# Routing the last token group ahead of the early expert tiles in a two-layer attention and mixture-of-experts kernel

## The chip, the cores and the metric

The kernel runs on one core of one Trainium2 chip (trn2). The metric is the device time of one execution in microseconds (us), less is better. The engines are TensorE (PE in the rows; PEld is its weight load), VectorE (DVE), ScalarE (ACT), GpSimd (POOL) and SyncE (SP), which here only issues DMAs.

## The reference, cut to what matters

Two layers, each cross-attention and then a mixture of experts, each behind a layer normalisation and added to the residual `x` of 16 x 128 tokens by 128 features. The change touches only the last block:

```python
def _L1_ffn_ref(x, Wg, W1, W2, W3):
    xt = x.reshape(B * S, D)
    scores = xt @ Wg.T                                   # 8 experts
    topk_scores, topk_idx = jax.lax.top_k(scores, 2)
    gate = jax.nn.silu(jnp.einsum('td,ehd->teh', xt, W1))
    up = jnp.einsum('td,ehd->teh', xt, W2)
    y = jnp.einsum('teh,edh->ted', gate * up, W3)
    onehot = jax.nn.one_hot(topk_idx, E, dtype=x.dtype)
    w = jnp.einsum('tke,tk->te', onehot, topk_scores)
    return jnp.einsum('te,ted->td', w, y).reshape(B, S, D)
...
x = x + _L1_ffn_ref(_layernorm(x, axis=-1), L1_ffn_Wg, L1_ffn_W1, L1_ffn_W2, L1_ffn_W3)
```

Each token goes to 2 of 8 experts. The kernel computes only these pairs.

## The kernel before, in words

The 2048 tokens are handled in four groups of 512 (`NG` = 4). In the second layer, attention is one software-pipelined loop over the groups. While group g is in attention, group g-1 is normalised (`norm_stats`, `norm_power`, `norm_scale`, `norm_turn`, `norm_copy`), its 8 logits per token are computed (`logits_tensor`), and it is routed (`route_vector`, five steps: copy the logits out of PSUM, `max`, `max_index`, casts, one-hot masks), counted (`count_vector`), ranked within its experts by three matmul groups (`ranks_tensor`) and given slots (`places_vector`). GpSimd then scatters its normalised rows to these slots in DRAM (`dispatch_pool`, L510, two indirect DMAs for each of four pieces of 128 tokens).

The last group has no attention behind it, so its normalisation and routing lie in the sparse stage, whose functions are `sparse_tensor`, `sparse_scalar`, `sparse_vector`, `sparse_pool` and `sparse_sync`. This stage computes tiles of 256 gathered rows that all have one expert. There are `NT` = 23 tiles: `EARLY` = 5 early ones, which hold only rows of the first three groups, and 18 others, which may hold rows of the last group too. `plan_vector` (L528 to L555) works out expert and start slot of each tile: `plan_vector(v, 0)` for the five, in attention's last steps, `plan_vector(v, 1)` for the 18.

A tile i has three hidden blocks j = 3i to 3i+2 (`nb` = 3):
- `turn_rows(i)` (PE, L1532) transposes its gathered rows into bank 6, `x_high` (ACT, L1594) and `x_low` (DVE, L1641) split them into a high and a low part. Bank 6 holds one tile's rows, so `turn_rows(i+1)` waits for `x_low(i)`.
- `up(j)` (PE, L678 to L680, six matmuls of 256 columns), `silu` (ACT, L1600), `multiply` (DVE, L1655), `high` (ACT, L1607), `low` (DVE, L1662), and `down(j)` (PE, L1557 to L1559), which runs three blocks behind `up` (`LAG` = 3). `up(j)` needs `multiply(j-3)`, and `down(j)` needs `low(j)`.
- `copy_out`, `turn_out` (L1565), `ready` (L1617), `aim` (DVE, L1648), and GpSimd's scatter of the result to `picked` (L1521).

The order of work on each engine is written out by hand. What sets it around the change:
- The loops of PE, ACT and DVE run over `X.parts`, first (0, 5), then (5, 23). Pieces for the last group are hung on fixed j of the first part.
- SyncE's queue (`sparse_sync`) is a fixed order of waits and fetches: weights 0 and 1; wait for the early dispatch; rows of tiles 0 to 4; weights 2 to 4; wait for the second plan; weights 5, 6, 7, 8, where weight i waits until tile i-5 has left its buffer (`h_used` at 3, 6, 9, 12); then the wait for the last group's dispatch (`dispatched`); then rows of tiles 5 to 8; then row i and weight i in turn from 9 on. A weight fetch is 1088 KB (L1481), a row fetch 130 KB (L1488).
- GpSimd's queue (`sparse_pool`): eight dispatches of the third group, `norm_power` (L317), eight dispatches of the last group, and then, two for each tile in order, the scatters of the results.

```python
for i in range(WBUFS, WBUFS + 4):
    fetch_weights(i)
sp.wait_ge(dispatched, 32 * BPG)
for i in range(EARLY, WBUFS + 4):
    fetch_rows(i)
for i in range(WBUFS + 4, NT):
    fetch_rows(i)
    fetch_weights(i)
```

Behind the last tile, SyncE waits for all scatters, reads `picked` back, VectorE adds the two weighted results of each token to `x` (L1696), and four DMAs write the output.

Of the kernel before, what the change touches and what calls it, by code (L numbers as in the profile page):

```python
# [50 lines left out]
NG = TOK // GROUP  # L51
# [145 lines left out]
def build(nc, a, out):  # L197
# [5 lines left out]
    with ExitStack() as ctx:  # L203
# [126 lines left out]
        def norm_turn(pe, phase, g):  # L330
            turns = norm_turns(phase, g)
            until(pe, turns.read, turns.before(("norm", phase, g)))
            pe.wait_ge(xn_ready, NORM_NO[phase, g] + 1)
            for b in range(BPG):
                ins = pe.transpose(turns.psum[:, tile(b)], xn[:, row(g * BPG + b)], ident[:, :])
            ins.then_inc(turns.filled, 1)
# [42 lines left out]
        def logits_tensor(pe, r):  # L379
            l, t0, nt = ROUTES[r]  # L380
            last = 2 * l + 1, (t0 + nt) // BPG - 1
            turns = norm_turns(*last)
            pe.wait_ge(turns.read, turns.done(("norm",) + last))
            until(pe, bank7.read, bank7.before(("logits", r)))
            for i in range(nt):
                ins = pe.matmul(bank[7][:, i * E:(i + 1) * E], xt[:, tile(t0 + i)], gw[l][:, :], start=True, stop=True)
            ins.then_inc(bank7.filled, 1)
# [1138 lines left out]
        def sparse_tensor(pe, X):  # L1526

            def turn_rows(i):
                pe.wait_ge(X.rows_got[i % ROWBUFS], 16 * (i // ROWBUFS + 1))
                until(pe, X.x_split, i)  # L1530
                for r in range(RPP):
                    ins = pe.transpose(bank[6][:, tile(r)], X.rows[i % ROWBUFS][:, row(r)], ident[:, :])  # L1532
                ins.then_inc(X.x_turned, 1)

            def up(j):
                i, hb = divmod(j, X.nb)
                width, c = X.width(hb), slice(hb * 128, hb * 128 + X.width(hb))
                if hb == 0:
                    pe.wait_ge(X.x_split, i + 1)
                    pe.wait_ge(X.w_got[i % WBUFS], 16 * (i // WBUFS + 1))  # L1540
                until(pe, X.multiplied, j - 2)
                for k, w in enumerate(("in", "up")):
                    ins = three(pe, bank[j % 3][0:width, k * SPARSE_T:(k + 1) * SPARSE_T], X.w(i, 0, w, c), X.w(i, 1, w, c),
                                X.x_hi[i % 3][:, :], X.x_lo[i % 3][:, :])
                ins.then_inc(X.h_ps, 1)

            def down(j):
                i, hb = divmod(j, X.nb)
                width, c = X.width(hb), tile(hb)
                ps = bank[4 + i % 2][:, 0:SPARSE_T]  # L1550
                if hb == 0:
                    until(pe, X.out_copied, i - 1)
                pe.wait_ge(X.hi_done, j + 1)
                pe.wait_ge(X.lo_done, j + 1)
                hi, lo = X.w(i, 0, "out", c, width), X.w(i, 1, "out", c, width)
                hh, hl = X.h_hi[j % RING][0:width, :], X.h_lo[j % RING][0:width, :]
                pe.matmul(ps, lo, hh, start=(hb == 0), stop=False)  # L1557
                pe.matmul(ps, hi, hl, start=False, stop=False)
                pe.matmul(ps, hi, hh, start=False, stop=(hb == X.nb - 1)).then_inc(X.h_used, 1)  # L1559

            def turn_out(i):
                pe.wait_ge(X.out_copied, i + 1)
                until(pe, X.out_ready, i)
                for r in range(RPP):
                    ins = pe.transpose(bank[3][:, tile(r)], X.out_t[i % 2][:, tile(r)], ident[:, :])  # L1565
                ins.then_inc(X.out_turned, 1)

            for turns in (bank2, bank3, bank6):
                pe.wait_ge(turns.read, len(turns.order))
            for i0, i1 in X.parts:  # L1570
                turn_rows(i0)
                turn_rows(i0 + 1)
                for j in range(X.nb * i0, X.nb * i1 + LAG + 2):
                    if j < X.nb * i1:
                        up(j)
                    if X.nb * i0 <= j - LAG < X.nb * i1:
                        down(j - LAG)
                    if j % X.nb == 0 and j // X.nb + 2 < i1:
                        turn_rows(j // X.nb + 2)
                    if j - 7 >= X.nb * i0 and (j - 7) % X.nb == 0:  # L1580
                        turn_out((j - 7) // X.nb)
                    if j == 1:
                        norm_turn(pe, 3, NG - 1)
                    if j == 3:
                        logits_tensor(pe, NG)
                    if j == 7:
                        ranks_tensor(pe, NG)

        def sparse_scalar(act, X):

            def x_high(i):
                act.wait_ge(X.x_turned, i + 1)
                until(act, X.h_ps, X.nb * (i - 2))
                act.activation(X.x_hi[i % 3][:, :], bank[6][:, 0:SPARSE_T], ACT.Copy).then_inc(X.x_high, 1)  # L1594

            def silu(j):
                width = X.width(j % X.nb)
                act.wait_ge(X.h_ps, j + 1)
                until(act, X.multiplied, j - 3)
                act.activation(X.act[j % RING][0:width, :], bank[j % 3][0:width, 0:SPARSE_T],  # L1600
                               ACT.Silu).then_inc(X.acted, 1)

            def high(j):
                width, r = X.width(j % X.nb), j % RING
                act.wait_ge(X.multiplied, j + 1)
                until(act, X.h_used, j - 3)
                act.activation(X.h_hi[r][0:width, :], X.h[r][0:width, :], ACT.Copy).then_inc(X.hi_done, 1)  # L1607

            def copy_out(i):
                act.wait_ge(X.h_used, X.nb * (i + 1))  # L1610
                until(act, X.out_turned, i - 1)
                act.activation(X.out_t[i % 2][:, :], bank[4 + i % 2][:, 0:SPARSE_T], ACT.Copy).then_inc(X.out_copied, 1)

            def ready(i):
                act.wait_ge(X.out_turned, i + 1)
                until(act, X.sent[i % OUTS], 16 * RPP * (i // OUTS))
                act.activation(X.out[i % OUTS][:, :], bank[3][:, 0:SPARSE_T], ACT.Copy).then_inc(X.out_ready, 1)  # L1617

            for i0, i1 in X.parts:
                x_high(i0)  # L1620
                x_high(i0 + 1)
                for j in range(X.nb * i0, X.nb * i1 + LAG + 3):
                    if j < X.nb * i1:
                        silu(j)
                    if X.nb * i0 < j <= X.nb * i1:
                        high(j - 1)
                    if j % X.nb == 1 and j // X.nb + 2 < i1:
                        x_high(j // X.nb + 2)
                    if j % X.nb == 0 and X.nb * i0 <= j - 6 < X.nb * i1:
                        copy_out((j - 6) // X.nb)  # L1630
                    if j % X.nb == 2 and X.nb * i0 <= j - 8 < X.nb * i1:
                        ready((j - 8) // X.nb)
                    if j == 2:
                        norm_copy(act, 3, NG - 1)

        def sparse_vector(v, X):

# [25 lines left out]
                                ALU.subtract).then_inc(X.lo_done, 1)  # L1663

            norm_stats(v, 3, NG - 1)
            x_low(0)
            norm_scale(v, 3, NG - 1)
            x_low(1)
            for i0, i1 in X.parts:
                if i0:  # L1670
                    x_low(i0)
                    x_low(i0 + 1)
                for j in range(X.nb * i0, X.nb * i1 + 1):
                    if j < X.nb * i1:
                        multiply(j)
                    if j > X.nb * i0:
                        low(j - 1)
                    if j % X.nb == 1 and j // X.nb + 2 < i1:
                        x_low(j // X.nb + 2)
                    if j % X.nb == 2:  # L1680
                        aim(j // X.nb)
                    if j == 4:
                        for step in range(3):
                            route_vector(v, NG, step)
                    if j == 5:
                        for step in (3, 4):
                            route_vector(v, NG, step)
                        count_vector(v, NG)
                    if j == 8:
                        places_vector(v, NG)  # L1690
                        plan_vector(v, 1)
            for g in range(NG):
                v.wait_ge(picked_in[g], 16)
# [193 lines left out]
```

## Time and profile before

| what | value |
|---|---|
| median of 3 runs | 827.23 us |
| lowest, highest | 825.7, 831.07 us |
| the profiled execution's own time | 829.22 us |
| its span | 827.4 us |
| mean granted TensorE clock | 0.959 of full |
| busy over the span: PE, DVE, ACT, POOL | 86%, 71%, 65%, 46% |

The profile is of one execution. Its span runs from its first to its last instruction; the 1.8 us between span and time lie around it. All times in rows are us from the span's start unless marked ns. The granted clock is 1.00 at 2.4 GHz and 0.50 at 1.2 GHz. The sparse stage begins at about 685 us.

### The profile page before, as it was taken

How to read it: one execution, taken by the hardware profiler on the slowest of the kernel's cores; microseconds unless marked ns; L12 is line 12 of the kernel's file. 1: busy time of each engine (PE TensorE's matmuls, PEld its weight loads, DVE VectorE, ACT ScalarE, POOL GpSimd, SP SyncE). 2: the span in 40 equal slices, each digit the busy share in tenths (PEclk: the TensorE clock that was granted, in tenths of full speed). 3: DMA queues.
4: the chain of work that ended last, by engine and by line, in shares of the span. 5: the costliest groups of instructions: out<-in, count | busy, mean ns of one | idle time of the engine just before them, and what ended most of it. 6: DMA issues, size and time to landing. Idle time of an engine off the chain costs nothing.

```text
span 827.4 us, 15594 instructions
## 1 busy us (share of the span) xinstructions
PE 708.6 (86%) x4446; PEld 531.6 (64%) x4446; DVE 586.0 (71%) x1430; ACT 536.2 (65%) x1707; POOL 382.3 (46%) x356
## 2 busy tenths in 40 slices
PE   4697988888899999999998999989999986769970
PEld 2244545444767777778686767767778766659970
DVE  4769596876578878877887775786785654737654
ACT  1685655757467888898786876665676723437760
POOL 4687566653023333331401584678636340435451
PEclk9999999999999999999999999999999997979995
DMA  5000999000312222201200043233100026479934
GB/s 166 1 1 2 154 165 128 1 2 1 103 53 105 77 77 76 75 23 54 105 0 2 1 138 109 82 112 125 61 2 27 2 73 250 150 265 336 361 116 152
DMA packets 42267, 77.20 MB, mean 93 GB/s; under 512 B 5548, under 2 KB 32432, under 8 KB 37328
## 3 DMA queue, kind: packets, MB, share of 16 engines
q1 hardware_dynamic: 39696, 72.06, 29.6%
q0 software_dynamic: 2496, 4.24, 1.5%
q8 instruction: 35, 0.57, 0.3%
q14 instruction: 40, 0.33, 0.1%
HBM read 53.37 MB, written 23.82 MB: 93 GB/s over the span
## 4 chain that ended last, share of the span: by engine, by line
PE 58%; DVE 20%; issue 9%; DMA 5%; ACT 3%; POOL 3%; DVEq 0%; SPq 0%; POOLq 0%; ACTq 0%
PE bank L678 9%; PE bank L680 8%; PE bank L679 8%; PE bank L770 5%; PE bank L749 5%; PE bank L784 4%; PE bank L1282 3%; DVE xn L322 3%; PE bank L1283 3%; PE bank L1284 3%; PE bank L810 3%; DMA y<-slots 3%; DVE hl__x L1345 2%; DVE negmax L984 2%; ACT p L882 1%
## 5 line engine op out<-in xcount | busy, mean ns | idle before, releaser
L882 ACT ACTIVATE p<-bank,negmax 128x128 f32<-128x128 f32 x512 | 181.1, 374 | 73.3 <-DVE negmax L984 73.0
L952 POOL TENSOR_TENSOR p<-p,rtotal 128x512 f32<-128x512 f32 x128 | 134.9, 1058 | 96.1 <-DVE rtotal L991 96.0
L984 DVE TENSOR_REDUCE negmax<-bank 128x4 f32<-128x512 f32 x128 | 87.7, 686 | 81.4 <-PE bank L680 43.6
L1345 DVE TENSOR_TENSOR hl__x<-h__x,hh__x 128x512 fp32r<-128x512 f32 x144 | 116.6, 825 | 37.8 <-ACT hh__x L1334 36.1
L1332 ACT ACTIVATE h__x<-bank,b 128x512 f32<-128x512 f32 x144 | 99.1, 688 | 44.9 <-PE bank L680 24.5
L882 ACT ACTIVATION_READ_ACCUMULATOR p<-bank,negmax 128x1 f32 x512 | 109.5, 214 | 0.0
L784 PEld LDWEIGHTS bank<-ident,p 128*128 128x128 f32 x512 | 64.4, 145 | 53.6 <-issue 28.0
L1334 ACT ACTIVATE hh__x<-bank,b 128x512 fp32r<-128x512 f32 x144 | 98.0, 681 | 0.0
L784 PE MATMUL bank<-ident,p 128*128 128x128 f32 x512 | 80.5, 281 | 6.8 <-POOL p L952 5.9
L700 ACT ACTIVATE k_hi<-bank 128x512 fp32r<-128x512 f32 x64 | 38.2, 599 | 66.0 <-PE bank L680 64.5
L770 PE MATMUL bank<-k,q 128*128 128x512 f32 x128 | 73.6, 660 | 7.8 <-issue 3.7
L1206 POOL TENSOR_TENSOR w_both<-w_raw,zeros 128x512 fp32r<-128x512 f32 x18 | 26.5, 1475 | 116.3 <-PE bank L1284 116.3
L1282 PE MATMUL bank<-hh__x,w_both 128*128 128x512 f32 x144 | 57.9, 402 | 8.7 <-DVE hl__x L1345 6.5
L1521 POOL DMA_INDIRECT picked<-out__s,goal x46 | 44.9, 976 | 43.8 <-DVE goal L1648 35.0
L890 ACT ACTIVATE pt<-bank 128x512 f32<-128x512 f32 x96 | 58.9, 614 | 8.3 <-PE bank L810 7.0
L317 POOL TENSOR_TENSOR rstd<-veps,minus_half 128x4 f32<-128x4 f32 x16 | 17.2, 1074 | 95.2 <-DVE veps L311 95.2
L749 PE MATMUL bank<-wo,ot 128*128 128x128 f32 x384 | 50.8, 285 | 11.6 <-DVE x L1046 9.0
L678 PE MATMUL bank<-halves,w_both 128*128 128x512 f32 x144 | 58.3, 405 | 0.4 <-issue 0.4
L1284 PE MATMUL bank<-hh__x,w_both 128*128 128x512 f32 x144 | 57.3, 398 | 0.0
L1283 PE MATMUL bank<-hl__x,w_both 128*128 128x512 f32 x144 | 57.2, 397 | 0.0
L679 PE MATMUL bank<-halves,w_both 128*128 128x512 f32 x144 | 57.0, 396 | 0.0
L680 PE MATMUL bank<-halves,w_both 128*128 128x512 f32 x144 | 56.9, 395 | 0.0
(197 smaller groups left out, 1782.7 us busy)
## 6 DMA issues: line engine op xcount, KB each, us to landing
halves<-w_split SPq DMA_DIRECT2D x13, 1088.0 KB, 7.5
w_both<-w_split SPq DMA_DIRECT2D x10, 1088.0 KB, 8.3
w_split<-w_both SPq DMA_DIRECT2D x8, 1088.0 KB, 5.0
slots<-blank SPq DMA_DIRECT2D x1, 8450.0 KB, 55.2
gate__x<-gate_rows SPq DMA_DIRECT2D x7, 1024.0 KB, 4.8
w_raw<-in_w SPq DMA_DIRECT2D x9, 512.0 KB, 3.9
y<-slots SPq DMA_DIRECT2D x23, 130.0 KB, 3.5
w_raw<-in_w SPq DMA_DIRECT2D x4, 544.0 KB, 5.9
```

The lines of the kernel that those rows point to most:

```text
L678: pe.matmul(ps, w_lo, m_hi, start=True, stop=False)
L679: pe.matmul(ps, w_hi, m_lo, start=False, stop=False)
L680: return pe.matmul(ps, w_hi, m_hi, start=False, stop=True)
L749: ins = pe.matmul(side_ps, A.ot[:, at + b * S:at + (b + 1) * S], A.wo[:, i * D:(i + 1) * D], start=(i == 0), stop=(i == parts - 1))
L770: ins = pe.matmul(ps[:, :], A.q[g % 2][:, tile(b)], A.k[block % 2][:, keys], start=True, stop=True)
L784: ins = pe.transpose(bank[2 + n % 2][:, j * 128:(j + 1) * 128], A.p[n % SLOTS][:, j * 128:(j + 1) * 128], ident[:, :])
L882: ins = act.activation(A.p[n % SLOTS][:, j * 128:(j + 1) * 128], bank[n % 2][:, j * 128:(j + 1) * 128], ACT.Exp, bias=negmax[:, col:col + ...
L952: p.tensor_tensor(pr, pr, rtotal[:, s:s + 4].rearrange("p (h o) -> p h o", o=1).to_broadcast([128, 4, 128]), ALU.mult).then_inc(A.normed, 1)
L984: v.tensor_reduce(negmax[:, s:s + 4], bank[n % 2][:, :].rearrange("p (h s) -> p h s", h=4), AX_X, ALU.max, negate=True).then_inc(A.maxed, 1)
L1332: act.activation(X.h[r][:, :], bank[r][:, :], ACT.Gelu, bias=bias).then_inc(X.acted, 1)
L1334: act.activation(X.h_hi[r][:, :], bank[r][:, :], ACT.Gelu, bias=bias).then_inc(X.hi_done, 1)
L1345: v.tensor_tensor(X.h_lo[r][:, :], X.h[r][:, :], X.h_hi[r][:, :].bitcast(F32), ALU.subtract).then_inc(X.lo_done, 1)
```

## The change

All pieces that the last group needs for its slots are moved forward in the three hand-written orders; nothing is added or removed, and GpSimd's and SyncE's programs stay as they are.

- TensorE: `norm_turn` and `logits_tensor` go from behind `up(1)` and `up(3)` to ahead of `turn_rows(0)`; `ranks_tensor` goes from j = 7 to j = 1.
- ScalarE: `norm_copy` goes from j = 2 to ahead of `x_high(0)`.
- VectorE: `norm_scale` goes ahead of `x_low(0)`, with route steps 0 to 2 behind it; steps 3 and 4 go between `x_low(0)` and `x_low(1)`; `count_vector` goes behind `x_low(1)`; `places_vector` goes from j = 8 to j = 0; `plan_vector(v, 1)` goes from j = 8 to j = 5.

```diff
             for turns in (bank2, bank3, bank6):
                 pe.wait_ge(turns.read, len(turns.order))
+            norm_turn(pe, 3, NG - 1)
+            logits_tensor(pe, NG)
             for i0, i1 in X.parts:
...
                     if j == 1:
-                        norm_turn(pe, 3, NG - 1)
-                    if j == 3:
-                        logits_tensor(pe, NG)
-                    if j == 7:
                         ranks_tensor(pe, NG)
...
+            norm_copy(act, 3, NG - 1)
             for i0, i1 in X.parts:
                 x_high(i0)
                 x_high(i0 + 1)
...
-                    if j == 2:
-                        norm_copy(act, 3, NG - 1)
...
             norm_stats(v, 3, NG - 1)
+            norm_scale(v, 3, NG - 1)
+            for step in range(3):
+                route_vector(v, NG, step)
             x_low(0)
-            norm_scale(v, 3, NG - 1)
+            for step in (3, 4):
+                route_vector(v, NG, step)
             x_low(1)
+            count_vector(v, NG)
             for i0, i1 in X.parts:
...
-                    if j == 4:
-                        for step in range(3):
-                            route_vector(v, NG, step)
+                    if j == 0:
+                        places_vector(v, NG)
                     if j == 5:
-                        for step in (3, 4):
-                            route_vector(v, NG, step)
-                        count_vector(v, NG)
-                    if j == 8:
-                        places_vector(v, NG)
                         plan_vector(v, 1)
```

## Rows read from the trace of the kernel before

**Rows 1.** Windows: us, busy of PE, PEld, DVE, ACT, POOL; clock; DMA share, GB/s
```profile
685.00:691.00 6.00, 0.21 (x1) 0.24 (x2) 1.65 (x10) 0.00 (x0) 1.04 (x1) 0.75 0.27 80
691.00:698.00 7.00, 5.97 (x28) 5.59 (x28) 3.39 (x10) 3.40 (x7) 0.00 (x0) 0.50 0.66 210
...
716.00:718.00 2.00, 2.00 (x12) 2.00 (x11) 0.72 (x4) 0.73 (x4) 1.50 (x2) 0.50 1.00 152
...
718.00:731.00 13.00, 4.75 (x34) 4.14 (x34) 2.65 (x8) 3.66 (x12) 9.83 (x11) 0.76 0.98 398
...
768.00:778.00 10.00, 10.00 (x87) 10.00 (x87) 6.67 (x21) 7.13 (x23) 5.46 (x6) 1.00 1.00 363
```
**Rows 2.** The chain that ended last: start, us, what (685 to 752 us)
```profile
682.51 5.33 DMA slots<-xn,place
...
688.58 2.07 DMA y<-slots
...
720.68 6.00 DMA slots<-xn,place
...
727.40 3.44 DMA y<-slots
...
745.09 0.22 PE bank L1532 x2
...
748.74 0.22 PE bank L1532 x2
```
**Rows 3.** Timeline where the early tiles start: start us, us, what [idle before]
```profile
686.84 1.04 POOL L317 TENSOR_TENSOR rstd<-veps,minus_half 128x4 f32<-128x4 f32 x1 [3.35 <-DVE veps L311]
...
690.79 0.66 PE L1532 MATMUL bank<-ident,y 128*128 128x128 f32 x2 [5.89 <-DMA y<-slots]
...
691.91 0.42 DVE L1641 TENSOR_TENSOR x_lo__s<-bank,x_hi__s 128x256 fp32r<-128x256 f32 x1 [5.16 <-ACT x_hi__s L1594]
...
692.25 1.11 DVE L322 TENSOR_SCALAR xn<-x,meanvar,rstd 128x128 f32<-128x128 f32 x4
...
695.92 1.05 PE L335 MATMUL bank<-ident,xn 128*128 128x128 f32 x4
...
698.88 0.58 ACT L341 ACTIVATE xt<-bank 128x512 f32<-128x512 f32 x1
...
699.61 1.03 PE L386 MATMUL bank<-gw,xt 128*128 128x8 f32 x8
```
**Rows 4.** Timeline of routing, places, plan and dispatch of the last group
```profile
702.90 0.18 DVE L418 COPY logit<-bank 128x32 f32<-128x32 f32 x1
...
704.01 0.16 DVE L425 FIND_INDEX8 topi<-top,logit 128x8 uint32<-128x8 f32 x1
...
704.87 0.16 DVE L428 CAST topf<-topi 128x8 f32<-128x8 uint32 x1
...
706.41 0.17 DVE L470 TENSOR_TENSOR carry<-before,combine 128x8 f32<-128x8 f32 x1
...
709.50 0.16 DVE L488 COPY load<-bank 128x8 f32<-128x8 f32 x1
...
710.56 0.17 DVE L500 CAST place<-spot 128x8 uint32<-128x8 f32 x1
...
711.54 1.04 POOL L510 DMA_INDIRECT slots<-xn,place  x1 [23.66 <-DVE place L500]
...
714.16 0.20 DVE L550 TENSOR_SCALAR slot_at<-number 128x18 uint32<-128x18 f32 x1
...
715.16 0.44 PE L1557 MATMUL bank<-hh__s,halves 96*128 96x256 f32 x1 [3.50 <-ACT hh__s L1607]
```
**Rows 5.** Timeline of the weight fetches ahead of tile 5, and PE's restart
```profile
715.11 1.58 SPq L1481 DMA_DIRECT2D w_both<-w_split  x2
...
721.43 0.34 SPq L1481 DMA_DIRECT2D halves<-w_split  x1
...
730.88 0.69 PE L1532 MATMUL bank<-ident,y 128*128 128x128 f32 x2 [7.13 <-DMA y<-slots]
```

## The prediction

> **What bounds the kernel now.** I read the page first (PE busy over most of the span, clock near full), then the windows over the sparse stage, the chain that ended last, and the timeline of every engine around the two places where the windows show PE idle.
>
> Almost all of the stage is PE at full rate: its tiles follow each other every 3.64 us (748.74 - 745.09, an exact pattern over most of the 18 late tiles) [rows 2]. Two holes are left. The first is in front of the early tiles: in 685 to 691 PE has 0.21 us of work [rows 1], because rows of tile 0 wait for the third group's dispatch, which lands at 687.84 (682.51 + 5.33), and for their own fetch, 688.58 to 690.65 [rows 2]. The second lies between early and late tiles: PE stops at 723.75 and restarts at 730.88, after 7.13 us idle on a row fetch [rows 5]. Follow this one back. The fetch went out at 727.40 and took 3.44 us; before it the chain has the last group's dispatch, from 720.68 on for 6.00 us [rows 2]; the dispatch began at 711.54, when `places` ended at 710.73 [rows 4]. So the late tiles hang on how early VectorE gets to the last group's places, and these are worked out in pieces between early tiles although `rstd` is there at 687.88 (686.84 + 1.04) [rows 3]. A third, smaller hole is inside the early tiles: VectorE plans from 710.73 to 714.36 in one go, and PE idles 3.50 us until 715.16 [rows 4].
>
> **The change part by part.** No instruction is added or removed; what counts is where each one lands.
>
> *Step 1, norm and logits ahead of tile 0.* `norm_scale` takes 1.11 us [rows 3] and can start at 688.0: it ends at 689.1. The four transposes took 1.05 us at half clock and ScalarE's copy 0.58 us [rows 3]: 690.85 with the waits. All this lies in the first hole. The eight logits matmuls took 1.03 us at full clock [rows 3]; the clock in 691 to 698 was 0.50 [rows 1], so I take 2.0 us: end at 692.85. Bounds are 1.0 and 2.1 us. They pass the old start of `turn_rows(0)`, 690.79 [rows 3], by 2.06 us.
>
> *Step 2, route steps 0 to 2 ahead of `x_low(0)`.* From the logits copy to the last `max_index` it took 702.90 to 704.17, 1.27 us [rows 4]. That gives 692.9 to 694.2. `turn_rows(0)` (0.66 us [rows 3]) and `x_high(0)` run beside it. So `x_low(0)` starts at 694.2 instead of 691.91 [rows 3]: the early tiles start 2.3 us late. Queued behind it are `turn_rows(1)`, `up(0)` and all that follows; the waits on one another are as before. This is the price of the change, and it is on the path.
>
> *Step 3, steps 3 and 4 and the count.* These took 704.87 to 706.58, 1.71 us [rows 4], interrupted by nothing but their own latencies. They run while ScalarE splits tile 1 and loads silu's table and PE does `up(0)`, and end near 697.4, when the first `multiply` is due. Cost 0; without that cover up to 0.5 us.
>
> *Step 4, ranks and places.* PE must pass `turn_rows(1)`, `up(0)`, `turn_rows(2)`, `up(1)`, 16 matmuls, then six for the ranks, each 0.213 us at half clock (5.97 us / 28 in 691 to 698 [rows 1]): 694.6 + 3.5 + 1.3 = 699.4. `places` takes 1.23 us (709.50 to 710.73 [rows 4]) to 700.7. GpSimd starts 0.8 us later (710.73 to 711.54 [rows 4]), at 701.5, and the last of the eight lands 9.14 + 6.00 us later [rows 2, 4], at 716.6 instead of 726.68: 10 us earlier. VectorE stands about 1.5 us on the ranks. PE does not feel it: it has three PSUM banks, and `down(0)` is due three blocks later.
>
> *Step 5, the plan.* Behind `places` VectorE owes five multiplies, five lows, two x_lows (0.36 us apart, as the 0.42 us of one overlap) and two aims: 4.7 us, 705.4. The plan takes 3.63 us [rows 4]: 709.05 instead of 714.36, 5.3 us earlier. PE idles through most of it as before, some 2.4 us instead of 3.50, since `down(5)` needs `low(5)`, at 709.8. `down(8)`, where PE restarted at 715.16 [rows 4], is three blocks on: 709.8 + 3.64 = 713.4. If the idle time drops the clock as it did before (0.50 in 716 to 718 [rows 1], a loss of 1.0 us there, and I take 1.6 us with what lies on both sides), it is 715.0. The end of the early tiles moves from 723.75 to between 720.4 and 722.0: the 2.3 us of delay are more than paid by norm, logits and routing no longer lying between the tiles.
>
> *Step 6, SyncE's queue.* It is unchanged, and ahead of the rows of tile 5 stand weights 5 to 8. Weight 5 went out 0.75 us behind the plan (714.36 to 715.11 [rows 4, 5]): now 709.8. Weight 8 waits for `down(11)` and went out at 721.43, 6.3 us behind 715.16 [rows 4, 5]: now 718.1 to 719.7. The rows of tile 5 follow by one fetch's pitch, 1.2 us (1.58 - 0.34 [rows 5]): 719.3 to 720.9. The dispatch, landed at 716.6, is no longer what they wait for; weight 8 is. So of 10 us won on the dispatch some 7 reach the issue of the rows.
>
> When do they land? At least 2.07 us behind their issue, as in an empty queue [rows 2]: 721.4. At most as long behind weight 5 as before, 730.84 - 715.11 = 15.7 us, if the DMA engines' volume decides (share 0.98 at 398 GB/s in 718 to 731 [rows 1]): 725.5. With the 3.44 us that they took behind a weight [rows 2]: 722.7 to 724.3. I take 724.8, nearer to the volume, since the same four weights and most of the same scatters must pass. PE restarts 6.0 us earlier than at 730.88. It has then idled 3 to 4 us, so I grant no gain of clock.
>
> The Trainium skill, "DMA: Bandwidth & Descriptors", section "Queues, rings and completion order", says that descriptors of SyncE's transfers are consumed in ring order on each DMA engine. By this rule the 130 KB of rows sit behind weight 8's 1088 KB and the value near 724 follows; if they could pass it, it would be the 2.07 us and 721.4 to 723.0. The trace bears the rule out, 3.44 us against 2.07 us.
>
> *Step 7, the late tiles.* They run at PE's pace, 3.64 us for each of 18. A tile moves a weight, rows and results, 1088 + 130 + 128 KB, 1.38 MB: 379 GB/s, where 363 GB/s came with DMA share 1.00 [rows 1]. That is near the edge, but the fetches are paced by buffers that come free, so the whole pattern moves with its start, and the first four tiles begin with their weights fetched. Cost 0, bounds 0 and 3 us. The tail behind the last tile is unchanged.
>
> Sum: 829.22 (the profiled execution) - 6.0 = 823.2 us. The median of the runs is 827.23, 0.24% lower: 821.2 us. A measurement of this kernel can tell about 1% (8.3 us) from no change, so the gain is real but under that line.
>
> **The rivals.** Times are against the median.
>
> *A larger gain, 817.* The rows land at 722.7 (8.2 us earlier), and PE, which stops at 720.4 to 722.0, waits so little that the clock stays full; it then saves about 2 us of ramp (22 matmuls at 0.213 instead of 0.115 us [rows 1]). For it: weight 5 starts 5.3 us earlier while weight 8 starts only 2 to 3 us earlier, so less is piled up when the rows go out. Against it: the share of 0.98.
>
> *The DMA engines take some back, 824.* The late tiles run close to the DMA rate (379 against 363 GB/s). If row fetches land later relative to PE, up to 3 us of new PE idle time appear in 745 to 790. Against it: the pacing of step 7.
>
> *No gain, 826.* If the row fetch of tile 5 is bound by PE's progress through weight 8 or by volume alone and the places come later than I work out, only 1 us is left. Against it: the dispatch ended the chain at 726.68, 5.3 us behind weight 8's issue.
>
> *Slower, 831.* PE's half clock. It lasted through 691 to 698 [rows 1]. Now PE's work starts with short bursts: transposes, a wait for the copy, logits, one `turn_rows`, 1.2 us of waiting for `x_low(0)`. If this keeps the clock at half through the early tiles, fifteen blocks cost 2.4 instead of 1.21 us, weight 8 goes out at about 731, its rows land at 735, 4 us later than before. It decides from the point where weight 8 goes out later than 726.2 (rows then later than 727.40 [rows 2]), which needs 6.5 us of extra loss. Against it: the clock came back by 698 before, within one stretch of continuous work.
>
> The Trainium skill, "TensorE: Matmul & The Clock Gate", section "What's actually happening", says that the chip sets the clock by how busy PE has recently been; by that rule work put into an idle stretch can as well bring full clock sooner. The trace shows only that the clock was 0.50 from 691 to 698 behind the hole.
>
> **How the numbers follow.** Forecast 0.50, with its own range 819.5 to 823; larger gain 0.20; DMA takes some back 0.15; no gain 0.08; slower 0.07. The range from 816 to 828 leaves out the slower case and the outer part of the larger gain, and takes in both ends of the landing (721.4 to 725.5, -9.5 to -5.4 us, and 3 us lost later). Faster by over 1%: the larger gain, 0.20. Slower by over 1% needs the half clock and 4 us more: 0.05. The rest, 0.75.
>
> **What would show it.** Right: `x_low(0)` near 694.2; last dispatch landed near 716.6 and weight 8, not the dispatch, as what SyncE waited for; plan ended near 709; PE's restart on tile 5 near 724.8; the late pitch still 3.64 us. Wrong: PE clock at half beyond 702; new DMA waits on rows after tile 5; a restart outside 721.4 to 725.5.

## The result and the profile after

| | median | range | ratio to the kernel before |
|---|---|---|---|
| before | 829.16 us (8 runs, with the 3 shown ahead) | 825.7 to 831.07 | 1 |
| after | 824.46 us (8 runs) | 822.52 to 826.25 | 0.9945, 95% interval 0.9926 to 0.9964 |

The change gains 0.55%, some 4.6 us of 829, with 3.0 to 6.1 us in the interval. That is clear of noise over these runs and under the 1% line of the prediction. Eight runs also put the kernel before at 829.16 us, 1.9 us above the median of three that the prediction started from. The profiled execution of after, 822.52 us, is the fastest of its eight; that of before, 829.22 us, lies in the middle of its own.

In the profiled execution of after (822.52 us, span 820.7) attention's last addition to the residual (VectorE, L1046) starts at 683.56, in that of before at 684.93. The code up to there is the same; so 1.37 us of the 6.7 us between the two spans are a difference of two executions. Below, "after, shifted" means a time of after plus 1.37, and it can be laid beside a time of before. (L1638, L1652, L1659 of after are L1641, L1655, L1662 of before.)

The head of the sparse stage, from the timeline of after: start, us, what, and the idle time before it.

```profile
683.56 0.30 DVE x L1046
```
```profile
687.80 1.09 PE L335 MATMUL bank<-ident,xn 128*128 128x128 f32 x4 [4.28 <-DVE xn L322]
...
689.67 1.85 PE L386 MATMUL bank<-gw,xt 128*128 128x8 f32 x8 [0.78 <-ACT xt L341]
...
692.75 0.40 DVE L1638 TENSOR_TENSOR x_lo__s<-bank,x_hi__s 128x256 fp32r<-128x256 f32 x1
...
697.93 0.17 DVE L488 COPY load<-bank 128x8 f32<-128x8 f32 x1 [1.40 <-PE bank L480]
...
699.00 0.17 DVE L500 CAST place<-spot 128x8 uint32<-128x8 f32 x1
...
707.25 0.30 DVE L550 TENSOR_SCALAR slot_at<-number 128x18 uint32<-128x18 f32 x1
...
708.23 0.36 PE L1557 MATMUL bank<-hh__s,w_both 96*128 96x256 f32 x1 [2.04 <-ACT hh__s L1605]
```

(The first fence is one row of the chain that ended last.) The logits took 1.85 us at half clock where they had taken 1.03 at full [rows 3], `x_low(0)` starts at 692.75 (shifted 694.12, against 691.91 [rows 3]), and the places are there at 699.17 (shifted 700.54, against 710.73 [rows 4]).

SyncE's fetches and PE's restart, from the timeline of after:

```profile
708.29 1.61 SPq L1481 DMA_DIRECT2D w_both<-w_split  x2
712.97 3.78 SPq L1481 DMA_DIRECT2D halves<-w_split  x2
717.67 5.03 SPq L1488 DMA_DIRECT2D y<-slots  x5
...
724.32 0.69 PE L1532 MATMUL bank<-ident,y 128*128 128x128 f32 x2 [5.58 <-DMA y<-slots]
```

Beside [rows 5] the reader sees all of it moved forward: weight 5 from 715.11 to 708.29, the first row fetch from 727.40 to 717.67. But PE's idle time ahead of tile 5 has shrunk only from 7.13 to 5.58 us. The chain that ended last says why, in one row that takes the place of two of [rows 2], the dispatch's 6.00 us and the fetch's 3.44 us:

```profile
716.41 0.34 SPq L1481
...
717.67 6.60 DMA y<-slots
```

The dispatch has left the chain. SyncE issues weight 8 and then, with no wait between, the rows, and these take 6.60 us. The windows of after (us, busy of PE, PEld, DVE, ACT, POOL; granted clock, DMA share, GB/s) show what they are stuck in, and the slow clock behind:

```profile
714.00:716.00 2.00, 2.00 (x18) 1.80 (x16) 1.15 (x4) 1.35 (x5) 1.70 (x2) 1.00 1.00 398
...
718.00:720.00 2.00, 0.44 (x2) 0.20 (x2) 0.00 (x0) 0.63 (x2) 1.39 (x3) 1.00 1.01 416
...
720.00:722.00 2.00, 0.00 (x0) 0.00 (x0) 0.00 (x0) 0.00 (x0) 1.62 (x2) 0.88 0.99 407
...
728.00:730.00 2.00, 2.00 (x11) 2.00 (x10) 0.42 (x1) 0.67 (x3) 0.00 (x0) 0.50 0.56 213
730.00:732.00 2.00, 2.00 (x12) 2.00 (x11) 1.68 (x5) 1.36 (x5) 0.00 (x0) 0.56 0.07 26
```

From restart to the end of the span it takes 96.4 us (820.7 - 724.32), before 96.5 (827.4 - 730.88). So the whole gain is the restart, 5.2 us earlier in its own frame (40.76 us behind L1046's last start instead of 45.95), and the late tiles neither add nor take.

They are not free of waits, though, in either kernel. PE's waits for rows behind the restart (us, times, longest), before and after, one fence each:

```profile
PE bank L1532 <- DMA y<-slots: 2.0, 3, 1.2
```
```profile
PE bank L1532 <- DMA y<-slots: 1.6, 3, 0.8
```

### The profile page after: what moved, and what is told of

Read it like the earlier page. It is cut to its first block, busy times and chain, and to the rows that moved or that the text cites. A ratio compares the mean times of both kernels' runs of the same rounds, so it can differ in the third digit from the quotient of the medians.

```text
span 820.7 us, 15593 instructions
## 1 busy us (share of the span) xinstructions
PE 704.7 (86%) x4446; PEld 529.1 (64%) x4446; DVE 585.3 (71%) x1430; ACT 536.4 (65%) x1707; POOL 383.0 (47%) x356
## 4 chain that ended last, share of the span: by engine, by line
PE 58%; DVE 21%; issue 10%; DMA 4%; ACT 3%; POOL 2%; DVEq 0%; SPq 0%; POOLq 0%; ACTq 0%
PE bank L678 9%; PE bank L680 8%; PE bank L679 8%; PE bank L749 6%; PE bank L770 5%; PE bank L784 4%; DVE xn L322 3%; PE bank L1282 3%; PE bank L810 3%; PE bank L1283 3%; PE bank L1284 3%; DMA y<-slots 3%; DVE hl__x L1345 2%; DVE negmax L984 2%; ACT p L882 2%
## 5 line engine op out<-in xcount | busy, mean ns | idle before, releaser
L678 PE MATMUL bank<-halves,w_both 128*128 128x512 f32 x144 | 58.0, 403 | 0.4 <-issue 0.4
L749 PEld LDWEIGHTS bank<-wo,ot 128*128 128x128 f32 x384 | 45.6, 194 | 17.2 <-DVE x L1046 11.1
L680 PE MATMUL bank<-halves,w_both 128*128 128x512 f32 x144 | 56.5, 393 | 0.0
```

The source lines that it names most:

```text
L678: pe.matmul(ps, w_lo, m_hi, start=True, stop=False)
L680: return pe.matmul(ps, w_hi, m_hi, start=False, stop=True)
L749: ins = pe.matmul(side_ps, A.ot[:, at + b * S:at + (b + 1) * S], A.wo[:, i * D:(i + 1) * D], start=(i == 0), stop=(i == parts - 1))
```

## The experiments

Ten kernels were run. "Restart" is the time from the start of the last L1046 to PE's first matmul of tile 5 in the profiled execution; it carries up to 1.5 us of another cause (see the last section), so two restarts that differ by less can't be told apart. The ratios are those of the timed runs.

| run | what is other than in after | restart, us | ratio, 95% interval |
|---|---|---|---|
| before | | 45.95 | 1 |
| after | | 40.76 | 0.9945, 0.9926 to 0.9964 |
| e6 | ranks, places and plan back | 44.57 | 0.9994, 0.9975 to 1.0013 |
| e3 | plan back | 44.56 | 0.9988, 0.9973 to 1.0003 |
| e4 | tile 5's rows from ScalarE's queue | 42.41 | 0.9945, 0.9918 to 0.9973 |
| e9 | weights 5 to 8 by half | 37.20 | 0.9920, 0.9895 to 0.9946 |
| e2 | rows ahead of weight 8 | 39.23 | 0.9897, 0.9859 to 0.9935 |
| e1 | rows ahead of weights 7, 8 | 35.86 | 0.9872, 0.9838 to 0.9906 |
| e7 | rows behind weight 5 | 36.10 | 0.9880, 0.9843 to 0.9917 |
| e8 | rows behind weight 6, row 9 early | 35.84 | 0.9867, 0.9838 to 0.9896 |
| e10 | e8, weights 9 to 22 by half | 34.97 | 0.9816, 0.9790 to 0.9841 |
| e5 | before, with e2's order of fetches | 44.21 | 0.9988, 0.9966 to 1.0010 |

**Which part of the change pays: e6 and e3.** In e6 only the head stays in front:

```diff
-                    if j == 1:
+                    if j == 7:
                         ranks_tensor(pe, NG)
...
-                    if j == 0:
-                        places_vector(v, NG)
-                    if j == 5:
+                    if j == 8:
+                        places_vector(v, NG)
                         plan_vector(v, 1)
```

> The changed kernel with its second half undone: norm, logits, route steps and count stay ahead of the early tiles, but ranks go back to j = 7 and places and plan to j = 8. Theory (putting norm and logits first costs 2.06 us in front and gives about as much back between the tiles; the gain is only in when places and plan come): places near 709.5 to 710.5 against 710.73, restart within 1.5 us of the kernel before, ratio 0.998 to 1.001. Rival (the moved head itself pays): restart 3 us and more earlier, ratio under 0.997.

Measured: 0.9994, no difference. The last `place` starts at 710.26 with L1046 at 685.99, 24.3 us behind it, against 25.6 before (710.56 - 684.93): norm, logits and route steps in front cost PE some 2 us and give somewhat more back. Here the rows still wait for the dispatch, which lands at 726.39 (its last scatter starts at 720.38 and takes 6.01 us). The rows of e6, from its timeline:

```profile
717.17 4.30 SPq L1481 DMA_DIRECT2D halves<-w_split  x2
727.14 4.97 SPq L1488 DMA_DIRECT2D y<-slots  x5
```

In e3 only `plan_vector(v, 1)` goes back to j = 8.

> The changed kernel with one part undone: the plan for the late tiles goes back from j = 5 to j = 8; places and dispatch stay early. Theory (the landing of the rows counts from weight 5, which waits for the plan): weight 5 goes out some 3.6 us later than 708.29, the landing is 2.5 to 4 us later, ratio 0.998 to 0.999. Rival (the early dispatch alone gives the gain): the restart stays near 724.3 and the ratio near 0.994.

Measured: 0.9988; its interval and that of after do not meet. Weight 5 goes out 29.4 us behind L1046 instead of 24.7. Some 1 us of that is likely the clock and not the edit (last section): PE was at half clock until 17.8 us behind L1046, in after until 14.0. The places, the fetches and the restart stand so in the timeline of e3:

```profile
696.38 0.17 DVE L500 CAST place<-spot 128x8 uint32<-128x8 f32 x1
...
710.19 1.45 SPq L1481 DMA_DIRECT2D w_both<-w_split  x2
712.41 2.95 SPq L1481 DMA_DIRECT2D halves<-w_split  x2
716.13 5.09 SPq L1488 DMA_DIRECT2D y<-slots  x5
...
725.37 0.69 PE L1532 MATMUL bank<-ident,y 128*128 128x128 f32 x2 [8.02 <-DMA y<-slots]
```

This is the sharpest result on the change. The dispatch is as early as in after (places at 696.38, 15.6 us behind L1046, against 15.4) and the rows go out 35.3 us behind L1046 (716.13 - 680.81), against 34.1. Yet they take 9.2 us, and 3.8 of the 5.2 us are gone. With the plan late, weights 5 to 8 go out in 5 us of one another, and the rows land 15.1 us behind weight 5 (725.3 - 710.19), as before (15.7) and after (16.0). The windows from weight 5 to that landing, of before, after and e3, one fence each, show the same load every time:

```profile
715.00:731.00 16.00, 7.59 (x46) 7.01 (x47) 4.37 (x14) 5.39 (x17) 12.03 (x14) 0.72 0.94 347
```
```profile
708.00:724.00 16.00, 9.40 (x74) 8.80 (x74) 7.08 (x22) 8.24 (x26) 11.67 (x12) 0.92 0.93 354
```
```profile
710.00:725.30 15.30, 5.98 (x45) 5.40 (x45) 4.38 (x14) 5.48 (x17) 7.77 (x8) 0.80 0.93 364
```

That is 5.6, 5.7 and 5.6 MB at a DMA share of 0.93 to 0.94. Four whole weights are 4.5 MB of it. So the moved plan is what pays, by letting weight 5 start earlier. The early places alone pay nothing that can be told from noise (restart 44.56 in e3, 44.57 in e6). That the early dispatch is needed too is worked out and not run: in e6 it lands 40.4 us behind L1046, and 2.07 us more for the rows [rows 2] would be past after's restart of 40.76.

**What the rows wait for: e1, e2, e9, e4.** In e1 SyncE's order is turned:

```diff
-            for i in range(WBUFS, WBUFS + 4):
+            for i in range(WBUFS, WBUFS + 2):
                 fetch_weights(i)
             sp.wait_ge(dispatched, 32 * BPG)
             for i in range(EARLY, WBUFS + 4):
                 fetch_rows(i)
+            for i in range(WBUFS + 2, WBUFS + 4):
+                fetch_weights(i)
```

> The changed kernel, with SyncE's order ahead of the late tiles turned to: weights 5 and 6, wait for the last group's dispatch, rows 5 to 8, weights 7 and 8. Theory (the rows of tile 5 land late because they stand in SyncE's queue behind weights 5 to 8 and their volume): the rows go out near 716 instead of 717.67, land within 2 to 4 us near 719, PE restarts near 719.5 instead of 724.32, directly behind the early tiles, and the clock doesn't fall: 5 us and up to 2 us of ramp, ratio to the kernel before 0.985 to 0.988. Rival A (the DMA engines' volume since weight 5 decides, whatever the order): restart within 1 us of 724.3, ratio 0.994. Rival B (weights 7 and 8, now later, are what is late next): PE waits on weights at tile 7 or 8, ratio 0.99 or worse.

Measured: 0.9872, about 10.6 us less than before and 6 less than after. From its windows and its timeline:

```profile
718.00:720.00 2.00, 1.42 (x10) 1.20 (x10) 0.51 (x2) 1.09 (x4) 1.11 (x2) 1.00 0.18 70
```
```profile
719.06 3.78 SPq L1488 DMA_DIRECT2D y<-slots  x4
...
721.36 0.44 PE L1534 MATMUL bank<-ident,y 128*128 128x128 f32 x2 [1.17 <-DMA y<-slots]
...
734.29 0.44 PE L1534 MATMUL bank<-ident,y 128*128 128x128 f32 x2 [2.46 <-DMA y<-slots]
```

When the rows go out the DMA engines are nearly empty (share 0.18), and they land 2.3 us later; PE idles 1.17 us. What they wait for now is the dispatch; SyncE's waits in 700 to 730 have it (us, times, longest):

```profile
SPq L1487 <- DMA slots<-xn,place: 7.0, 1, 7.0
```

Part of the gain goes at 734.29, where PE waits 2.46 us for rows 9, which stand behind weights 7 and 8 and took 8.17 us. Rival B is right only in that something later is late next: it is rows, not weights, and the ratio is not 0.99 or worse.

e2 is the same with weight 7 left ahead of the rows (`range(WBUFS, WBUFS + 3)`).

> The same with only weight 8 behind the rows: weights 5, 6, 7, dispatch, rows 5 to 8, weight 8. Theory (queue order): the rows stand behind weight 7, which went out at 712.97 and is mostly in by 718: landing 719 to 721, restart near 720.5, 4 us earlier than 724.32, ratio 0.988 to 0.990. Rival A (volume of four weights whatever the order): as the changed kernel, 0.994.

Measured: 0.9897. The ratio lies inside what the theory gave, but the restart does not: it came 1.5 us earlier than in after (39.23 against 40.76), not 4, and the profile shows no cause for the rest. With four runs the interval of e2 reaches 0.9935 and overlaps that of after (0.9926 to 0.9964), so the 4 us between the two ratios are not a firm size. In its profile the rows went out 32.1 us behind L1046 (715.46 - 683.39), 2.0 us earlier than in after and 1.5 earlier than in e1, but with weight 7 issued only 1.4 us ahead of them they took 7.1 us to land, where e1's took 2.3. The earlier issue lost to the emptier machine. The rows landed 13.5 us behind weight 5, with three weights ahead of them where four took 15.1 to 16.0.

```profile
714.03 0.34 SPq L1481 DMA_DIRECT2D halves<-w_split  x1
715.46 4.09 SPq L1488 DMA_DIRECT2D y<-slots  x4
```
```profile
722.62 0.69 PE L1534 MATMUL bank<-ident,y 128*128 128x128 f32 x2 [2.88 <-DMA y<-slots]
```

In e9 order and waits are as in after, but four fetches are halved; the kernel leaves out the low parts of these weights:

```diff
+                part = slice(0, WCOLS if 5 <= i <= 8 else 2 * WCOLS)
-                sp.dma_start(X.weights(i).bitcast(F32), w_split[span(e, 128), :]).then_inc(X.w_got[i % WBUFS], 16)
+                sp.dma_start(X.weights(i).bitcast(F32)[:, part], w_split[span(e, 128), part]).then_inc(X.w_got[i % WBUFS], 16)
```

> The changed kernel, with weights 5 to 8 fetched by half (the first 544 KB of each; the low parts stay what the buffer held, so these four tiles are computed with wrong low parts). Order and waits are the same. Theory (the volume in flight decides when the rows of tile 5 land): they go out at the same point and land 2 to 3.5 us later instead of 6.60, restart 3 to 4.5 us earlier than in the changed kernel, ratio 0.989 to 0.991. Rival (a fixed cost of the row fetch, or the dispatch): landing stays near 6.6 us, ratio 0.9945.

Measured: 0.9920, just above the expected 0.989 to 0.991. The interval, 0.9895 to 0.9946, takes in most of that and, at its edge, the rival's 0.9945, so the ratio alone does not decide; the landing does. The rows go out about where they did in after (33.6 us behind L1046, there 34.1), land in 3.5 us instead of 6.60, and PE restarts 3.6 us earlier:

```profile
718.61 4.95 SPq L1489 DMA_DIRECT2D y<-slots  x5
...
722.21 0.69 PE L1533 MATMUL bank<-ident,y 128*128 128x128 f32 x2 [2.38 <-DMA y<-slots]
```

So the volume of weights 5 to 8 in flight is shown as the cause of the late landing: rows 3 us sooner with the same order and waits. Whether it acts by the order within SyncE's ring or by the engines' shared rate was e4's question: tile 5's rows are fetched by ScalarE, behind its last work on the early tiles.

```diff
+                if i0:
+                    act.wait_ge(planned, 2)
+                    act.wait_ge(dispatched, 32 * BPG)
+                    at = act.value_load(slot_at[0:1, i0:i0 + 1], min_val=0, max_val=BLOCKS)
+                    act.dma_start(X.rows[i0 % ROWBUFS], slots[span(at, 128), :]).then_inc(X.rows_got[i0 % ROWBUFS], 16)
...
-            for i in range(EARLY, WBUFS + 4):
+            for i in range(EARLY + 1, WBUFS + 4):
                 fetch_rows(i)
```

> The changed kernel with one DMA moved: the 130 KB of tile 5's rows are fetched from ScalarE's queue, behind its last work on the early tiles, near 719.2, instead of from SyncE's at 717.67. Theory (order within SyncE's ring holds the rows behind weight 8): though issued 1.5 us later they land 2 to 3.5 us after their issue, near 722, instead of 724.27; PE restarts 2 us earlier, ratio 0.991 to 0.993. Rival A (bandwidth of the DMA engines, shared by all queues): 5 us and more to landing, restart at 724.3 or later, ratio 0.994 to 0.996.

Measured: 0.9945, as after. From its timeline and its chain:

```profile
720.90 0.42 ACTq L1623 DMA_DIRECT2D y<-slots  x1
```
```profile
720.90 5.15 DMA y<-slots
```

In a queue of its own the fetch still took 5.15 us, against 2.07 in an idle machine [rows 2], and it landed 16.8 us behind weight 5 (726.05 - 709.24), no sooner than the 16.0 of after. This is what Rival A had expected in all three of its numbers. So my theory of order within SyncE's ring fell as the chief cause, and a load that all queues share is what fits. By the Trainium skill, "DMA: Bandwidth & Descriptors", section "Queues, rings and completion order", each DMA engine takes the rings it has work for in turn, a packet at a time; that would let a small fetch pass a large one. This trace shows no such passing. It does not rule it out either: the fetch went out 37.2 us behind L1046, 1.6 us later than expected, behind ScalarE's last copies and a register load, SyncE's fetches of the next rows had begun ahead of it (718.67), and no run fetches rows from ScalarE's queue in an idle machine, so what that queue costs by itself is not known.

**Is the order of fetches enough without the change: e5.** The kernel before, with e2's order of fetches.

> The kernel before (nothing routed early) with SyncE's order weights 5, 6, 7, wait for the dispatch, rows 5 to 8, weight 8. Theory (there the late dispatch holds the rows, and queue order matters little): the rows still go out only when the dispatch lands, near 726, and land 2.1 to 3 us later instead of 3.44: restart 0.5 to 2.5 us earlier, ratio 0.997 to 1.000. Rival (queue order alone is worth what it is worth in the changed kernel, some 3 us and more of 830): ratio 0.995 or less, and the change would not be needed for it.

Measured: 0.9988, interval 0.9966 to 1.0010, as the theory had it. The rows wait for the dispatch until 725.77 and land 2.2 us later. In the timed runs this order is worth 1.0 us on the kernel before (between -0.8 and 2.8) and 4.0 us on the changed one, in the profiles 1.7 (45.95 - 44.21) and 1.5 us. So e5 and e2 do not show that the order is worth more with the places early. e1's order does move the restart by 4.9 us on the changed kernel. On the kernel before it wasn't run, but there the rows already land 3.44 us behind their issue, so beside the 2.07 us of an empty machine [rows 2] only some 1.4 us are left to save as long as the dispatch lands when it does.

**How far it goes: e7, e8, e10.** Both e7 and e8 fetch row 9 ahead of weight 8 and then weight 9; e8's order is w5, w6, dispatch, r5, r6, r7, r8, w7, r9, w8, w9; e7's is

```diff
-            for i in range(WBUFS, WBUFS + 4):
-                fetch_weights(i)
+            fetch_weights(5)
             sp.wait_ge(dispatched, 32 * BPG)
-            for i in range(EARLY, WBUFS + 4):
-                fetch_rows(i)
-            for i in range(WBUFS + 4, NT):
+            fetch_rows(5)
+            fetch_rows(6)
+            fetch_rows(7)
+            fetch_weights(6)
+            fetch_rows(8)
+            fetch_weights(7)
+            fetch_rows(9)
+            fetch_weights(8)
+            fetch_weights(WBUFS + 4)
+            for i in range(WBUFS + 5, NT):
```

> The changed kernel with SyncE's order weight 5, dispatch, rows 5, 6, 7, weight 6, row 8, weight 7, row 9, weight 8, weight 9, and then as before. Theory (the dispatch's landing, 6.3 us in the run with weights 5 and 6 ahead, is slowed by the weights in flight): with only weight 5 ahead it lands 1 to 3 us earlier, PE restarts on tile 5 with little or no idle time and at full clock, 6 to 7 us earlier than in the changed kernel, and the wait of 2.46 us for rows 9 goes: ratio 0.980 to 0.985. Rival (the weights, later now, are what tiles 6 to 8 wait for): PE stalls of 2 us and more on weights between tiles 5 and 9, ratio 0.987 or more.

> The same with weight 6 ahead of the dispatch: weights 5, 6, dispatch, rows 5 to 8, weight 7, row 9, weight 8, weight 9. Theory: restart as with rows before weight 7 (1 us idle behind the early tiles), without the 2.46 us wait for rows 9: ratio 0.984 to 0.987, 1 to 3 us slower than with only weight 5 ahead. Rival (weights in flight don't slow the dispatch): restart as with only weight 5 ahead, and no difference between the two.

Measured: 0.9880 and 0.9867, the same within their intervals, and the same as e1. In e7 the dispatch did land earlier (SyncE's rows out at 716.21, 31.8 us behind L1046, against 33.6 in e8) and tile 5's rows were there before PE was: its restart at 720.50 directly follows the early tiles, whose end is late by the clock (last section). But the theory set e7 1 to 3 us ahead of e8, and no difference came, as the rival of e8 had it; and that fewer weights made the dispatch land earlier is not shown (last section). In the ratio the expected 0.980 to 0.985 was missed: PE waits 2.4 us for rows 10, which stand behind weights 8 and 9 and took 9.38 us. e8 has 1.16 us of that wait. Behind the restart PE waits on rows for 4.9 us in all in e1, 4.2 in e7 and 4.5 in e8, where it was 1.6 in after. e10 asks whether those waits are order or rate: it is e8 with weights 9 to 22 halved, and it leaves out their low parts.

> The kernel with weights 5, 6, dispatch, rows 5 to 8, weight 7, row 9, weight 8, weight 9, with weights 9 to 22 fetched by half (544 KB each; those tiles are computed with wrong low parts). Theory (once PE restarts early, the late tiles are held by the DMA engines' rate, and row fetches land late): PE's idle times behind tile 9 vanish, the end comes 2 to 4 us earlier than with whole weights, ratio 0.982 to 0.985. Rival (those idle times come from the order of fetches and waits alone): they stay, ratio 0.9867.

Measured: 0.9816, just past the expected 0.982 to 0.985. The windows of after, e8 and e10 over 740 to 790, one fence each:

```profile
740.00:790.00 50.00, 48.39 (x409) 47.78 (x408) 35.89 (x106) 37.67 (x119) 25.65 (x27) 1.00 0.91 325
```
```profile
740.00:790.00 50.00, 46.66 (x394) 46.01 (x392) 34.75 (x102) 36.33 (x115) 23.30 (x24) 1.00 0.91 321
```
```profile
740.00:790.00 50.00, 50.00 (x428) 50.00 (x427) 37.20 (x109) 39.17 (x124) 26.97 (x28) 1.00 0.59 178
```

With half the bytes 3.3 us of idle time vanish (50.00 - 46.66) and the ratio falls by 0.51%, 4.2 us. So the waits for rows in the late tiles come from the volume of the weights. They stand in after already (50.00 - 48.39 = 1.6 us), and the earlier restart makes them some 3 us longer (4.5 - 1.6 in e8). That is what the prediction's second rival takes of the gain of a better order; in after it took nothing more than in before. The version with the lowest ratio that computes everything is e8, 818.88 us against 829.26; e1 and e7 can't be told from it.

## Why the prediction was right, and where its sizes were off

The forecast was 6.0 us less, 821.2 us; measured were 4.6 us less (3.0 to 6.1) and 824.46 us. Of the 3.3 us between the two times 1.9 are the median of three runs it started from, the rest is the gain. The time lies inside the range of 816 to 828 but above the forecast's own 819.5 to 823, where the DMA rival's 824 stands; that is not that rival's doing, as the late tiles waited on rows for 1.6 us against 2.0. The sign and the place held: the late tiles' start moves forward and nothing else counts. The sum had the mechanism too, but not its weights.

- *What holds the late tiles.* The prediction's reading of the kernel before ends in "the late tiles hang on how early VectorE gets to the last group's places". In e3 the places are as early as in after, and 1.4 of 5.2 us are left. The plan behind the places is the stronger hold, since it releases weight 5; the sum had it, in steps 5 and 6.
- *Steps 1 to 4.* `x_low(0)` at 694.2, in the shifted trace 694.12; places at 700.7, there 700.54. The 2.3 us in front cost no time at the end, and e6 shows the head alone to be neutral within 1.6 us. The last scatter starts at 710.60 (shifted), forecast 710.64. That it lands 6.00 us later is the one part that probably failed: after shows no wait for it, but in e1, where weight 5 again goes out 0.9 us ahead of the last scatter, it took 7.65 us.
- *Step 5.* Plan ended at 709.05, there 708.92. PE idled 2.04 us through it, forecast 2.4. The clock did not fall there, so the early tiles ended at 720.1 (shifted), just under the low bound of 720.4.
- *Step 6, issue.* Weight 5 at 709.8, there 709.66; weight 8 at 718.1 to 719.7, there 717.78; rows at 719.3 to 720.9, there 719.04. Both are 0.3 us ahead of the forecast's early end. That the rows would follow weight 8 and not the dispatch is in the chain, but barely: in e1, where they wait for the dispatch, they go out 33.6 us behind L1046, in after 34.1.
- *Step 6, landing: the term that was mis-sized.* I took 724.8, between 3.44 us behind a weight and 15.7 us behind weight 5; it was 725.64, just past the volume bound of 725.5, and PE's restart at 725.69 (shifted) is one of the prediction's own signs of being wrong. The rows land 15 to 16 us behind weight 5 in before, after and e3, whatever the dispatch does. The bound by volume was not an end of the range but the answer, and e9 shows it. It makes 5.2 us of 6.0. That 0.8 us is so little is partly luck: the fetch went out 8.4 us earlier instead of "some 7", and then took 6.60 us instead of some 4 to 5.5, and the two errors pull against each other.
- *Step 6, the reason.* I leaned on the order in SyncE's ring, and read 3.44 us against 2.07 as bearing it out. A load shared by all queues gives the same two numbers, and e4, where the fetch had a queue of its own and was no faster, speaks for the shared load.
- *Step 7.* Cost 0, as it was in after. But the tiles do not all run at PE's pace, as the step has it: PE waits on rows for 2.0 us of them in before and 1.6 in after. The DMA edge I named (379 against 363 GB/s) is real and costs more when PE restarts earlier still: shown for e8 by e10, and likely, by the same waits, in e1 and e7.
- *The rivals.* The larger gain did not come, since the landing was late and the clock fell between 720 and 722. "No gain" is what e3 measures, though with the places early and the plan late, not by the way that rival had. The half clock through the early tiles did not occur in after: it was back at full by 698. A milder form did, in e2, e3, e4 and e7, with half clock until 17.8 to 18.8 us behind L1046, where before had it until 13.3. Whether the head in front brings that in some executions is open: the two profiled executions without it, before and e5, do not show it, and of the ten with it six do not either.

The rest between 5.2 us in the profile and 4.6 us in the runs lies within the interval, and the profile of after is of its fastest run.

## What to carry to other kernels

When a transfer is waited for, first ask what is in flight when it goes out, then what it waits for: here the places came 10 us earlier, the fetch went out 8.4 us earlier, and the data landed 5.2 us earlier. Small fetches that open the next stage belong ahead of bulk prefetches that are only due tiles later: on the changed kernel that moved the restart by 4.9 us (e1). What the same turn of the order would bring elsewhere depends on how long such a fetch takes there: 3.44 us in the kernel before, with some 1.4 to save, and 6.60 in the changed one. Halving the bytes of the suspected bulk, order unchanged, tells volume from waits; read it from the landing, as the time alone may not decide.

## What the runs showed of the hardware that I had not expected

- The granted clock's return in the early tiles differs between executions of nearly the same program. The windows of e7 and of e8, one fence each:

```profile
698.00:702.00 4.00, 4.00 (x21) 4.00 (x21) 3.35 (x16) 1.70 (x6) 1.20 (x2) 0.50 1.02 429
```
```profile
698.00:702.00 4.00, 4.00 (x28) 3.99 (x28) 2.52 (x15) 2.86 (x7) 0.00 (x0) 0.73 0.87 339
```

  With 0.61 over 700 to 704 in e7, half clock lasted until about 703.1, 18.7 us behind L1046; in e8 (0.73 over 698 to 702) until about 700.2, 12.8 us behind it. The plan's last instruction started 24.6 to 24.8 us behind L1046 in e2, e4 and e7, and 23.1 to 23.7 in after, e1, e8, e9 and e10. Two profiles of this kernel compare to no better than 1.5 us, even with their frames aligned.
- A row fetch of 130 KB took 2.2 us with DMA share 0.18, 3.5 us behind halved weights, 3.44 us in before, where it went out 6 us behind the last whole weight, and 5.15 to 9.2 us where whole weights had just gone out. The dispatch varied too, and why is open: tile 5's rows went out 6.6 us behind the start of its last scatter with one weight in flight (e7), 8.4 us with two (e1 and e8), but again 6.8 us with two in e2 and 6.7 with three in before. What e1 and e8 have that e2 and e7 have not is that weight 5 went out 0.9 us ahead of the last scatter's start and not 0.5 us behind it.
